# DLRM forward on one core: front in units of 64 samples, two units in turn in G and E, head reordered

## The diff under test

A unit has 64 samples instead of 128, and four units make a segment. One gather now loads two tables for 64 samples, so a unit has 13 gathers, four chunks (of 4, 4, 4 and 1 gathers) and four Gram steps. G and E keep their sizes and hold two units in turn. The pause between a unit's chunks and its Gram steps in the weave is gone. The list of the head is reordered: the last bottom layers come earlier, most of segment 0's front stands among the bottom layers, and the x0 step and two weight splits stand ahead of the rest of the last unit. For the bottom layers ScalarE writes hi itself, by a second read of PSUM, where VectorE cast it from the staged copy. VectorE makes the lo part of the raw weights in pieces of 256 columns. The pair additions are eight, over groups of columns, in place of 26; Z has 384 columns instead of 352, with zero rows in the weights for those that are no pairs. Left out below is what follows from that for the index arithmetic, the pads of Z, two waits and the host's layout.

```diff
@@ -38,12 +38,13 @@
 BATCH = 2048
 TILE = 512
 TILES = BATCH // TILE
-SEG_UNITS = [2] * 8
+SEG_UNITS = [4] * 8
 SEGS = len(SEG_UNITS)
-UNITS = BATCH // P
+UNIT = 64
+UNITS = BATCH // UNIT
 FIRST_UNIT = [sum(SEG_UNITS[:s]) for s in range(SEGS)]
-WIDE = [P * n for n in SEG_UNITS]
-BASE = [P * n for n in FIRST_UNIT]
+WIDE = [UNIT * n for n in SEG_UNITS]
+BASE = [UNIT * n for n in FIRST_UNIT]
 TABLES = 26
 VOCAB = 12500
 D = 128
@@ -59,15 +60,20 @@
 CHUNK = 4
-CHUNKS = -(-TABLES // CHUNK)
-WIDTH = [min(CHUNK, TABLES - CHUNK * k) for k in range(CHUNKS)]
-FULL = CHUNK * (TABLES // CHUNK)
+RUN = 8
+QUADS = TABLES // RUN
+LOADS = UNIT * TABLES // P
+CHUNKS = -(-LOADS // CHUNK)
+WIDTH = [min(CHUNK, LOADS - CHUNK * k) for k in range(CHUNKS)]
+FULL = RUN * QUADS
 BOTTOM = TABLES
 GROUPS = 4
-GRAMS = P // (S * GROUPS)
+GRAMS = UNIT // (S * GROUPS)
 FWDS = -(-ITEMS // CHUNK)
 PAIR_TILES = 3
-PAIR_ROWS = [P, P, PAIRS + 1 - 2 * P]
+PAIR_COLS = [(23, 26), (19, 23), (15, 19), (11, 15), (7, 11), (5, 7), (3, 5), (0, 3)]
+PAIR_SLOTS = sum((b - a) * (ITEMS - 1 - a) for a, b in PAIR_COLS)
+PAIR_ROWS = [P, P, PAIR_SLOTS + 1 - 2 * P]
 BOT_SIZES = [512, 256, 128]
@@ -80,11 +86,12 @@
 SLOTS = 4
 RAW_HEAD = 10
 RAWC = 1024
-
-
-def pair_at(n):
-
-    return sum(ITEMS - 1 - i for i in range(n + 1, COLS))
+PIECE = 256
+
+
+def pair_at(lo):
+
+    return sum((b - a) * (ITEMS - 1 - a) for a, b in PAIR_COLS if a > lo)
 def fwd_columns(f):
@@ -109,9 +116,8 @@
 def front_steps(seg):
-    steps = []
-    for U in range(FIRST_UNIT[seg], FIRST_UNIT[seg] + SEG_UNITS[seg]):
-        steps += [("chunk", U, k) for k in range(CHUNKS)] + [PAUSE] + gram_steps(U)
+    units = range(FIRST_UNIT[seg], FIRST_UNIT[seg] + SEG_UNITS[seg])
+    steps = [st for U in units for st in [("chunk", U, k) for k in range(CHUNKS)] + gram_steps(U)]
     return steps[AHEAD if seg > 0 else 0:]
@@ -155,7 +161,7 @@
     bottoms = [("bottom", 0, b) for b in range(4)]
     for t in range(TILES + 1):
-        for b in ((t + 1, 0), (t + 1, 1), (t, 4), (t + 1, 2), (t + 1, 3), (t, 5), (t - 1, 6)):
+        for b in ((t + 1, 0), (t + 1, 1), (t, 4), (t + 1, 2), (t, 5), (t + 1, 3), (t, 6)):
             if 0 <= b[0] < TILES:
                 bottoms.append(("bottom", *b))
     at = {("bottom", 0, 3): [("raw", 3), ("pads",)], ("bottom", 0, 4): [("raw", 4)]}
@@ -164,21 +170,24 @@
         at.setdefault(bottoms[i], []).append(r)
     for c, i in enumerate(HEAD_SPLIT):
         at.setdefault(bottoms[i], []).append(("split", 0, c))
-    front = [st for st in front_steps(0) if st != PAUSE]
+    front = front_steps(0)
+    last = SEG_UNITS[0] - 1
+    late = [("chunk", last, k) for k in range(2, CHUNKS)] + gram_steps(last)
+    front = [st for st in front if st not in late]
     steps = [("raw", r) for r in range(3)]
     for i, b in enumerate(bottoms):
         steps.append(b)
         steps += at.get(b, [])
         for _ in range(HEAD_FRONT.count(i)):
             steps.append(front.pop(0))
-    steps += front[:2] + [("split", 0, c) for c in range(len(HEAD_SPLIT), SLOTS)] + front[2:]
-    steps += fwd_steps(0, 0, FWDS) + [("x0", 0)] + back_steps(0, 0, 2) + ahead_steps(1) + back_steps(0, 2, 3)
+    steps += front + [("x0", 0)] + [("split", 0, c) for c in range(len(HEAD_SPLIT), SLOTS)] + late
+    steps += fwd_steps(0, 0, FWDS) + back_steps(0, 0, 2) + ahead_steps(1) + back_steps(0, 2, 3)
     return steps
-HEAD_FRONT = [3, 5, 8, 11, 14, 16, 18, 20, 21, 22, 23, 23, 24, 24, 25, 25, 26, 26, 27]
-HEAD_RAW = [8, 10, 13, 16, 22]
+HEAD_FRONT = [3, 5, 8, 10, 11, 11, 12, 12, 13, 14, 15, 16, 17, 17, 18, 18, 19, 20, 22, 23, 24, 24, 25, 25, 26, 27]
+HEAD_RAW = [9, 12, 14, 16, 23]
 HEAD_SPLIT = [24, 26]
@@ -287,11 +296,11 @@
         G = sb("G", [P, TABLES * D], F32)
         E = sb("E", [P, 2, P, ITEM_PITCH], F32R)
-        X = sb("X", [P, SEG_UNITS[0] * P // S, ITEMS], F32)
+        X = sb("X", [P, SEG_UNITS[0] * UNIT // S, ITEMS], F32)
         R = sb("R", [P, ITEMS, S, ITEMS], F32)
-        Z = sb("Z", [P, S, PAIRS + 1], F32)
+        Z = sb("Z", [P, S, PAIR_SLOTS + 1], F32)
         ident = sb("ident", [P, P], F32)
-        idx_all = sb("idx_all", [P, UNITS * TABLES], I32)
+        idx_all = sb("idx_all", [P, UNITS * LOADS], I32)
         tp = ctx.enter_context(nc.psum_tensor("tp", [P, 2, 512], F32))
         gp = ctx.enter_context(nc.psum_tensor("gp", [P, 2, GROUPS, 2, GRAM_N], F32))
...
@@ -327,6 +336,15 @@
         y_stored = sem("y_stored")
         block = ctx.enter_context(nc.Block())
+
+        def loaded(U, j):
+
+            at = (U % 2 * LOADS + j) * D
+            return G[:, at:at + D]
+
+        def unit_items(U):
+
+            return slice(U % 2 * UNIT, (U % 2 + 1) * UNIT)
         def run(engine, step):
...
@@ -395,13 +413,14 @@
             for U in range(UNITS):
                 for k in range(CHUNKS):
-                    if U > 0:
-                        pool.wait_ge(tp_done, TP_AT["chunk", U - 1, k])
+                    if U > 1:
+                        pool.wait_ge(tp_done, TP_AT["chunk", U - 2, k])
                     for i in range(WIDTH[k]):
-                        t = CHUNK * k + i
-                        pool.indirect_dma_start(G[:, t * D:(t + 1) * D], None, tables,
-                                                bass.IndirectOffsetOnAxis(idx_all[:, U * TABLES + t:U * TABLES + t + 1], 0)
-                                                ).then_inc(gathered[k], 16)
+                        j = CHUNK * k + i
+                        at = U * LOADS + j
+                        pool.indirect_dma_start(loaded(U, j), None, tables,
+                                                bass.IndirectOffsetOnAxis(idx_all[:, at:at + 1], 0)
+                                                ).then_inc(gathered[U % 2][k], 16)
         def segment_out(seg):
@@ -421,12 +440,12 @@
         def item0_views(U):
-            return (*(E[:, h, :, BOTTOM].rearrange("d (g s) -> d g s", s=S) for h in range(2)), item0_source(U))
+            return (*(E[:, h, unit_items(U), BOTTOM].rearrange("d (g s) -> d g s", s=S) for h in range(2)), item0_source(U))
         def gram_views(s, U, h):
             rows = ITEM_PITCH if s < S - 1 else ITEMS
-            q = P // S * (U - FIRST_UNIT[unit_segment(U)]) + GROUPS * h
+            q = UNIT // S * (U - FIRST_UNIT[unit_segment(U)]) + GROUPS * h
             at_s = slice(s * ITEM_PITCH, s * ITEM_PITCH + ITEMS)
             return X[32 * s:32 * s + rows, q:q + GROUPS], gp[32 * s:32 * s + rows, h % 2, :, :, at_s]
@@ -435,9 +454,10 @@
         def chunk_views(U, k):
-            hi, lo = (E[:, h, :, CHUNK * k:CHUNK * k + WIDTH[k]] for h in range(2))
             src = tp[:, tp_bank(("chunk", U, k)), 0:WIDTH[k] * P]
-            return hi, lo, src.rearrange("d (p i) -> d p i", i=WIDTH[k])
+            first, width = RUN * k, min(RUN, TABLES - RUN * k)
+            hi, lo = (E[:, h, unit_items(U), first:first + width] for h in range(2))
+            return hi, lo, src.rearrange("d (p i) -> d p i", i=width)
         def out_tiles(b):
@@ -472,14 +492,17 @@
         @block.scalar
         def _(act):
-            def empty_split(st, col, w):
+            def empty_split(st, col, w, hi=None):
                 n, ns = BLK_AT[st], SPLIT_AT[st]
                 if ns > 2:
                     act.wait_ge(h_lo, ns - 2)
                 act.wait_ge(block_done, n)
-                act.activation(staged[:, (ns - 1) % 2, 0:w], mp[:, mp_bank(st), 0:w], ACT.Relu,
-                               bias=biases[:, col:col + 1]).then_inc(block_emptied, 1)
+                last = act.activation(staged[:, (ns - 1) % 2, 0:w], mp[:, mp_bank(st), 0:w], ACT.Relu,
+                                      bias=biases[:, col:col + 1])
+                if hi is not None:
+                    last = act.activation(hi, mp[:, mp_bank(st), 0:w], ACT.Relu, bias=biases[:, col:col + 1])
+                last.then_inc(block_emptied, 1)
             def step(kind, *a):
                 st = (kind, *a)
@@ -503,7 +526,7 @@
                 elif kind == "bottom":
                     t, b = a
                     if b < BOT_SPLIT:
-                        empty_split(st, bottom_tiles(t, b)[2], TILE)
+                        empty_split(st, b, TILE, bottom_tiles(t, b)[0])
                     else:
                         act.wait_ge(block_done, BLK_AT[st])
                         act.activation(bottom_out[:, t * TILE:(t + 1) * TILE], mp[:, mp_bank(st), :], ACT.Relu,
@@ -519,8 +542,8 @@
                                        ).then_inc(block_emptied, 1)
                 elif kind == "chunk":
                     U, k = a
-                    if k == 0 and U > 0:
-                        act.wait_ge(gp_done, GRAMS * U)
+                    if k == 0 and U > 1:
+                        act.wait_ge(gp_done, GRAMS * (U - 1))
                     if k == CHUNKS - 1:
                         seg = unit_segment(U)
                         tile = (BASE[seg] + WIDE[seg] - 1) // TILE
@@ -566,12 +589,21 @@
```

(74 more changed lines are left out.)

## What the kernel has to compute

```python
x = numerical_input                                  # 2048 x 13
for w, b in bot_params:                              # 512, 256, 128
    x = relu(x @ w.T + b)
bottom = x
emb = vmap(lambda tbl, idx: tbl[idx])(emb_tables, categorical_inputs.T)
concat = concatenate([bottom[:, None, :], transpose(emb, (1, 0, 2))], axis=1)   # 2048 x 27 x 128
inter = einsum('bnd,bmd->bnm', concat, concat)
inter_flat = inter[:, ti, tj]                        # 351 pairs under the diagonal
y = concatenate([bottom, inter_flat, pad], axis=1)   # 480 columns
for w, b in top_params[:-1]:                         # 1024, 1024, 512, 256
    y = relu(y @ w.T + b)
return y @ w.T + b                                   # 1 output
```

## Where the time went without the edit

| what | value |
|---|---|
| median of 3 runs | 649.37 us |
| profiled execution, its own time / its span | 648.41 us / 646.6 us |
| TensorE (PE) busy, share | 598.6 us, 93% |
| VectorE (DVE) busy, share | 443.6 us, 69% |
| ScalarE (ACT) busy, share | 348.8 us, 54% |
| GpSimd (POOL) busy, share | 419.1 us, 65% |
| gathers | 416, mean 1.001 us, with 118.3 us of issue time between them |
| mean granted TensorE clock | 0.966 |
| share of the chain that ended last | PE 77%, POOL 8%, DVE 7% |

### One profiled run, no edit

The page is one execution under the profiler, slowest core; times in us unless marked ns, Lnnn a source line. Parts: engine busy times, 40 slices in busy tenths (PEclk is TensorE's granted clock), DMA queues, the critical chain, the costliest instruction groups (busy, mean ns, idle before and its releaser), DMA issues.

```text
span 646.6 us, 12768 instructions
## 1 busy us (share of the span) xinstructions
PE 598.6 (93%) x4688; PEld 566.7 (88%) x4688; DVE 443.6 (69%) x1312; ACT 348.8 (54%) x964; POOL 419.1 (65%) x425
## 2 busy tenths in 40 slices
PE   2777858989999999999999999999999999999997
PEld 1556647989999998999899999999999999998997
DVE  5887675895877677766677677766776677666322
ACT  3655664674656465556555555655564656464212
POOL 6777777777767777777777777777777777300000
PEclk9998956996999999999999999999999999999999
DMA  4453681289854995299728981698359944873390
GB/s 134 119 173 86 176 316 46 51 275 352 332 208 133 323 332 199 78 325 330 251 54 295 329 307 52 245 330 301 110 180 319 324 159 132 313 282 139 121 368 33
DMA packets 30705, 139.56 MB, mean 216 GB/s; under 512 B 8851, under 2 KB 9107, under 8 KB 18355
## 3 DMA queue, kind: packets, MB, share of 16 engines
q1 hardware_dynamic: 17332, 111.46, 48.0%
q0 software_dynamic: 13312, 27.29, 14.7%
HBM read 126.12 MB, written 12.59 MB: 215 GB/s over the span
## 4 chain that ended last, share of the span: by engine, by line
PE 77%; POOL 8%; DVE 7%; issue 3%; ACT 3%; DMA 1%; ACTq 0%; POOLq 0%
PE mp L681 20%; PE mp L682 19%; PE mp L683 19%; PE gp L787 8%; POOL G L402 7%; PE tp L771 7%; PE tp L796 3%; DVE X L619 3%; DMA G<-tables,idx_all 1%; PE tp L807 1%; ACT staged L481 1%; DVE B L564 1%; DVE A L564 1%; ACT R L546 1%; DVE B L573 1%
## 5 line engine op out<-in xcount | busy, mean ns | idle before, releaser
L402 POOL DMA_INDIRECT G<-tables,idx_all x416 | 416.5, 1001 | 137.7 <-issue 118.3
L481 ACT ACTIVATE staged<-mp,biases 128x256 f32<-128x256 f32 (+1 forms) x200 | 99.7, 501 | 184.8 <-PE mp L683 181.4
L538 ACT ACTIVATE X<-gp 32x108 f32<-32x108 f32 (+1 forms) x512 | 129.1, 252 | 47.5 <-PE gp L787 37.8
L619 DVE TENSOR_TENSOR X<-gp,X 32x108 f32<-32x108 f32 (+1 forms) x512 | 136.2, 266 | 15.8 <-ACT X L538 7.5
L787 PE MATMUL gp<-E 128*123 128x256 f32 x512 | 86.1, 295 | 9.9 <-DVE X L619 7.2
L567 DVE SCALAR_TENSOR_TENSOR E<-E,tp 128x512 fp32r<-128x512 f32 (+1 forms) x112 | 72.1, 646 | 20.7 <-ACT E L532 19.6
L787 PEld LDWEIGHTS gp<-E 128*123 128x123 f32 x512 | 71.8, 193 | 14.9 <-DVE X L619 11.8
L681 PE MATMUL mp<-B,W 128*128 128x256 f32 (+2 forms) x272 | 81.3, 299 | 1.4 <-ACT staged L481 0.9
L573 DVE CAST A<-staged 128x256 fp32r<-128x256 f32 (+1 forms) x112 | 38.6, 344 | 64.0 <-ACT staged L481 62.8
L532 ACT ACTIVATE E<-tp 128x512 fp32r<-128x512 f32 (+1 forms) x112 | 63.6, 568 | 33.4 <-PE tp L771 33.2
L771 PE MATMUL tp<-ident,G 128*128 128x128 f32 x416 | 66.3, 283 | 14.6 <-DMA G<-tables,idx_all 10.4
(11 more groups left out here) (85 smaller groups left out, 1268.7 us busy)
## 6 DMA issues: line engine op xcount, KB each, us to landing
Wring<-w_split SPq DMA_DIRECT2D x42, 1024.0 KB
A<-w_split SPq DMA_DIRECT2D x42, 1024.0 KB
G<-tables,idx_all POOLq DMA_INDIRECT x416
raw<-wstream SPq DMA_DIRECT2D x12, 512.0 KB, 5.2
w_split<-Wring SPq DMA_DIRECT2D x6, 1024.0 KB, 6.7
w_split<-A SPq DMA_DIRECT2D x6, 1024.0 KB, 8.6
raw<-wt SPq DMA_DIRECT2D x5, 512.0 KB, 3.7
raw<-xt SPq DMA_DIRECT2D x2, 384.0 KB, 3.9
```

Source lines behind the costliest of these rows:

```text
L402: pool.indirect_dma_start(G[:, t * D:(t + 1) * D], None, tables, bass.IndirectOffsetOnAxis(idx_all[:, U * TABLES + t:U * TABLES + t + 1], ...
L481: act.activation(staged[:, (ns - 1) % 2, 0:w], mp[:, mp_bank(st), 0:w], ACT.Relu, bias=biases[:, col:col + 1]).then_inc(block_emptied, 1)
L538: act.activation(dst, src[:, :, 0], ACT.Copy).then_inc(gp_act, 1)
L619: last = dve.tensor_tensor(dst, src[:, :, 1], dst, ALU.add)
```

## Timing with the edit

Run time went up by 1.8%.

The change makes the kernel slower: 659.91 us median (657.64 to 660.89, 4 runs) against 649.43 us (647.54 to 650.4, 4 runs), a ratio of 1.0177 with a 95% interval of 1.0146 to 1.0207.

The account below looks back on a forecast made before the run. The prediction took TensorE, busy 69.5 of 70 us in a steady stretch, to set the end from about 107 us. From 649.4 us it took 7 (head) and 6 (first segment), added 1 (lost pause): 637 us, 8 times in 10 between 625 and 650.

Parts of the forecast that it names:

- the steady stretch: 70 us after the head, TensorE busy 69.5 us with 590 matmuls; forecast hardly to move, as matmul and gather counts stay.
- 1 us over all segments: Weave without the pause: a Gram step has one block slot less for its chunk's eviction; plus 1 us.
- the strongest way to the other side: Rival: lost pause stalls TensorE about 0.3 us in each of 28 steady units, double eviction delays head; about 655 us; slower 0.15.
- The head: Before the first layer block at 107.10 us: fewer Gram steps behind the last chunk and wider pair additions, minus 7 us.
- four Gram steps in place of eight: End of the head: halves about 11.9 us from 85.26 us to the forward transposes at 97.19, minus 6 us.
- wider pair additions: In the head: eight wider additions in place of 26 save about 1 us more.
- The second eviction on ScalarE: Bottom layers: casts leave VectorE, but ScalarE evicts the same blocks again, 24 times 0.686 us; no gain counted.
- The first segment: Behind the head: units of 64 ask for gathers more evenly; two thirds of 9.3 us counted back, minus 6 us.
- The row with the 78 missing matmuls: Profile row for 130 to 200 us in the first segment: 512 matmuls where a steady stretch holds 590.
- my 9.3 us: First segment's loss: 78 missing matmuls at 0.119 us each, of which two thirds were counted back.

## Afterwards

### Why the prediction was wrong

The prediction was 637 us with a range of 625 to 650; the kernel takes 659.91 us, 1.8% slower than before.

**The main cause: the lost block slot between a unit's last chunk and its first Gram step.** I said that the steady stretch hardly moves and counted 1 us over all segments for the pause that the change takes out. This is the step that failed. A steady segment takes 69.8 us after and 67.9 before, which is 11.6 us over six of them, nearly all of the 12.5 us by which the profiled span grew (the medians are 10.5 apart). The eviction of the last chunks takes 1.8 us and the one slot that is left gives 1.4, so that Gram matmuls waited for E 17 times from 200 to 600 us, about three times in a segment, where none did before. From start to start three such waits cost 1.9 us, the whole growth of a segment. With at least two slots put back in the changed kernel, these waits were gone, the segment took 68.6 us and the kernel 650.94 us. With the pause alone taken out of the kernel before, its segment rose from 67.9 to 68.8 us and its time to 652.39 us.

I had named this as the strongest way to the other side, 0.3 us in each of 28 units together with a head held up by the double eviction, but gave slower only 0.15. Half of that rival came true: the waits did (about 0.5 us for a unit), the double eviction did not. Its 655 us lies near the result, but is not the sum that it states: 649.4 and 28 times 0.3 are 658. I never set the eviction chain against the length of a slot, though both could be read from the trace of before: 12 matmuls at 0.119 us are 1.4 us, and ScalarE and VectorE need 0.6 and 0.7 us for a full chunk alone, with the next small chunk and the bottom item behind it. The layer matmuls behind the waiting Gram step in TensorE's list wait with it: where it started at 236.19 us, the next of them started at 236.76.

**The head: -7 us forecast, +2.9 measured.** I counted that four Gram steps in place of eight stand behind the last chunk, 6 us less, and that wider pair additions save 1 us. Both came: the last Gram steps take 6.5 us (93.80 to 100.33) where they took 11.9, and the additions 2.14 us where they took 3.20. What failed is that I took the start of the last Gram steps as fixed; it moved from 85.26 to 93.80 us. Two weight splits stand ahead of the last chunk, as they did before the change. Before, their raw weights had landed and ScalarE did both from 81.12 us without a wait. After, the raw weights of the second were still under way (a DMA of 4.18 us from 86.05): their transfer began when VectorE had finished the split that used the buffer before (at 86.0 us; before the change at 77.1). ScalarE waited for them, and TensorE stood still for 5.9 us ahead of the last Gram steps. With those splits moved behind the front, the head ended 5.7 us earlier than after the change and 2.8 us earlier than before it; with the two slots put back as well, it ended 1.3 us earlier than before. The rest of the delay seems to lie in the bottom layers: the Gram steps that no longer stand at the end stand among the bottom layers now, whose last block is evicted at 85.39 us after and at 77.92 before. That this move is what delays the bottom layers is read from the two traces and was not tried alone.

**The second eviction on ScalarE: no gain counted, and none found.** With the cast back on VectorE the first transposes of Z, which end the head, began at 105.6 us against 105.8 and the kernel took 661.22 us.

**The first segment: -6 us forecast, -1.6 measured.** TensorE's waits for gathers did go:

```profile
PE tp L771 <- DMA G<-tables,idx_all: 3.6, 2, 2.8
```

This is the kernel before from 107 to 180 us; the kernel after has none. In their place it waits there for E (1.9 us in Gram steps, 1.9 in transposes) and for X (2.0), and transfers of raw weights stand in its chain (7.73 us from 144.60, 6.29 from 154.92) where gathers stood. With two slots put back no Gram step waits for E there, and the first segment's period (from its first transposes of Z to those of the next segment) fell from 77.1 to 73.5 us. What the gathers were worth stays open, because the clock differs. Before the change TensorE stood still for 2.8 us until 145.96 us, and its granted clock was 0.50 from 145.2 to 155.2 us, with 39 matmuls in that stretch; after the change the same stretch has a clock of 1.00 and 63 matmuls. The row with the 78 missing matmuls showed 0.93, and I put them all down to the gathers: 0.07 of 70 us, up to 4.9 of my 9.3 us, can be the clock (an estimate from that row). With the pause alone taken out of the kernel before, a gather wait of 2.9 us stayed, but the clock did not fall behind it.

With the two slots put back and the weight splits moved behind the front, the kernel took 647.93 us, ratio 0.9997 (0.9979 to 1.0016) to the kernel before: the two misplaced waits explain the slowdown, and the rest of the change gains nothing that can be measured. One reason is on the trace: even with the slots put back, a steady segment takes 68.6 us, 0.7 us more than in units of 128, or 4 us over six segments, where the earlier head and the shorter first segment together gain 5.7 us (the head ends at 101.6 us for 102.9, the first segment's period is 74.3 for 78.7, at a granted clock of 0.98 for 0.89). The 0.7 us are one more late Gram step and two late groups of transposes in a segment; the transposes come with the order in which the slots were put back.

### What to carry to other kernels

Where a saturated engine runs a fixed list, set each producer's eviction chain against the work that stands between producer and consumer, in us, before taking a spacer out: halving a unit doubles how often the chain must fit. A step that waits for a DMA must not stand in an in-order list ahead of a step that the critical engine needs soon; when the list is reordered, look at when the step runs that frees the buffer of that DMA. Before a gap is put down to a wait, read the granted clock of its stretch. Work moved from the end of a stage into its middle is a gain only where the middle has room (here read from the traces, not tried alone).

### What the runs showed of the hardware

A wait of 0.43 us costs TensorE more than its length: in the case above the Gram step starts at 236.19 us, 0.72 us after the layer matmul ahead of it (235.47), where 0.12 us is usual between starts, so the loss is 0.6 us. The record of the matmul ahead is 0.28 us long, and the wait is counted from its end.

Cutting a chunk to a quarter does not cut its eviction to a quarter: VectorE's write of E takes 0.68 us for 512 columns and 0.28 us for 128. Likewise the lo part of 1024 weight columns took 1.22 us in one piece, and 0.42 us for each piece of 256 (four of them 1.43 us). The Trainium skill, page "VectorE: DVE Perf Modes", section "The TRN2 errata", tells of a fixed cost for each instruction and gives (N + 151) / 0.96 ns for an fp32 tensor_tensor, with 691 ns measured for 512 columns; for 256 the formula gives 424 ns, an estimate. The trace of the kernel after agrees, with 691 ns for 512 columns (A from the staged copy) and 420 ns for 256 (the weight pieces).
